# Loading the skewed position scores with one DMA per unit instead of two, in an attention and GRU kernel

## The chip, the cores and the metric

The kernel runs on one core of one Trainium2 chip. The metric is the device time of one execution in microseconds (us), smaller is better.

## The reference

The inputs are x (4 batches, 256 positions, 128 features), a side input of 16 columns per batch and a condition vector per batch. The reference computes:

```
c = gelu(x W^T + fc_bias + low-rank term of the side input + cond)
q, k, v = projections of c to 16 heads of 64
dots[i,j] = q_i . k_j / 8
pos[i,j]  = q_i . rel_emb[clip(i - j, -64, 64) + 64] / 8
x = x + softmax(dots + pos) v Wo + bo
h_t = GRU step over t = 0..255 (state 4 x 128, weights 128 x 128, conditioned gates)
x = x + top-1 mixture of 8 experts (hidden 64) applied to h
```

The change touches only how pos reaches its place. The last "x +" is in the reference as written; what matters here is that attention of all positions up to t must be done before GRU step t.

## The kernel before

Attention is cut into 16 groups: four chunks of 64 query positions (CH) times four batches. Each group has 8 units (PAIRS), a unit being two heads, whose 2 x 64 queries fill 128 partitions. There are 128 units.

For each unit there are two products on PE. `scores` (L412) multiplies q with all 256 keys. `positions` (L403) multiplies q with the 132 columns of the relative embedding, flipped; ACT copies the result into a row of 512 columns in `e_sb` (`move_e`, L673), one of four buffers (u % 4), and fills both ends with the clipped values. Row r of this table must be shifted by r columns (the distance i - j). The kernel does this shift through DRAM: SP stores a window of EW = 319 columns of 128 rows into `skew[u]` (`skew_unit`, L268 to L270, 1276 bytes for each partition), and reads it back with a row step of 318 instead of 319 elements (`unskew_unit`, L273 to L278), starting at column 63, 256 columns (1024 bytes) for each partition, into `pos[:, u, :]`. The shift starts anew for each of the two heads of a unit, at row 64, so there are two loads, one for each half of the partitions.

The order of SP's queue is written out: for unit u of group g it waits for e_ready, issues the store, then waits for the landing of the store three units earlier (BEHIND = 3) and issues its loads. The store's landing also frees the e_sb buffer that `move_e` of four units later waits for (L677). The loads of a unit raise the semaphore `pos_in[u]`, by 16 each.

DVE's `scores` (L843 to L851) waits for the product (qk_done), for pos_in[u] (L846) and for the p buffer, adds pos and takes the row minimum (L850). ACT then takes the exponential (L689), PE transposes p (L421), DVE or ACT copies it (`move_pt`, L861 or L692), PE multiplies with v (L428), DVE normalises (L873), and after the last unit of a group PE transposes and projects (`heads_apart`, `project`), DVE adds the residual (L881). Everywhere in this chain the engines work through fixed orders: on PE, unit u has `positions` of the next group, `scores`, then the transposes of unit u - 1 and the values of unit u - 2 (`unit_stages`, L468). The table e of a group is made one group ahead of its scores.

The kernel has three stages. First come the loads and k, q and v for all positions (up to about 65 us); the position tables of group 0 are made beside them (FIRST_E). Then groups 0 to 4 (EARLY = 5) run alone. Then the GRU runs for 256 steps in 16 periods of 16 steps; beside it groups 5 to 15 run, one group in each period, one unit in two steps (`window`, L961), and after these the experts' tiles with their stores of the result (L298: 128 partitions on the SBUF side; on the DRAM side four batches, 32 positions and 128 features).

Of the kernel before, what the change touches and what calls it, by code (L numbers as in the profile page):

```python
# [24 lines left out]
B, T, D = 4, 256, 128  # L25
# [5 lines left out]
CH = 64  # L31
# [6 lines left out]
EW = T + CH - 1  # L38
# [20 lines left out]
def build(nc, x, side, cond, w_cond, fc_bias, wq, wkv, wo, bo, rel,  # L59
          w_z, u_z, c_z, b_z, w_r, u_r, c_r, b_r, w_c, u_c, c_c, b_c,  # L60
          gate_w, w_gate, w_up, w_down, out):
    with ExitStack() as ctx:
        def sb(name, shape, dt=F32):
            return ctx.enter_context(nc.sbuf_tensor(name, shape, dt))

        def sem(name):
            return ctx.enter_context(nc.semaphore(name))

        bank = [ctx.enter_context(nc.psum_tensor(f"bank{i}", [128, 512], F32)) for i in range(8)]
        skew = nc.dram_tensor("skew", (PAIRS, 128, EW), F32, kind="Internal").ap()  # L70
# [39 lines left out]
        pos = sb("pos", [128, PAIRS, T])  # L110
# [52 lines left out]
        pos_in = [sem(f"pos_in{u}") for u in range(PAIRS)]  # L163
# [55 lines left out]
        def s_bank(u, beside):  # L219
            return bank[4] if beside else bank[2 + u % 2]  # L220
# [23 lines left out]
        @block.sync  # L244
        def _(sp):
            sp.dma_start(x_nat[:, :, :], x.rearrange("b (a p) d -> p (b a) d", p=128)).then_inc(ld["x"], 16)
            sp.dma_start(f_nat[:, :, :], side.rearrange("b a p r -> p (b a) r")).then_inc(ld["cond"], 16)
            for e in range(2):
                sp.dma_start(rel_nat[:, e, :], rel[0:128, :]).then_inc(ld["rel"], 16)

                sp.dma_start(rel_end[e * DH:(e + 1) * DH, 0:1], rel[2 * POS:2 * POS + 1, :].rearrange("a d -> d a")).then_inc(ld["rel"], 16)
                sp.dma_start(rel_end[e * DH:(e + 1) * DH, 1:2], rel[0:1, :].rearrange("a d -> d a")).then_inc(ld["rel"], 16)
            sp.dma_start(wo_sb[:, :, :], wo.rearrange("(u p) d -> p u d", p=128)).then_inc(ld["att"], 16)
            for k, vec in enumerate((bo, b_r, b_z, b_c)):
                sp.dma_start(cols[:, k + 1:k + 2], col(vec)).then_inc(ld["gru"], 16)
            sp.dma_start(gate_nat[:, :], gate_w).then_inc(ld["ffn"], 16)
            for j, w_ in enumerate((w_gate, w_up)):
                sp.dma_start(ffn_nat[:, j, :].rearrange("p (a d) -> p a d", a=4),
                              w_.rearrange("e n d -> (e n) d").rearrange("(a p) d -> p a d", p=128)).then_inc(ld["ffn"], 16)
            sp.dma_start(ffn_nat[:, 2, :].rearrange("p (e n) -> p e n", e=EXPERTS),  # L260
                          w_down.rearrange("e d n -> d e n")).then_inc(ld["ffn"], 16)
            for k, (w_, u_, c_) in enumerate(((w_r, u_r, c_r), (w_z, u_z, c_z), (w_c, u_c, c_c))):
                sp.dma_start(wc[:, k, :], c_).then_inc(ld["gru"], 16)
                sp.dma_start(wx[:, k, :], w_).then_inc(ld["gru"], 16)
                sp.dma_start(wu[:, k, :], u_).then_inc(ld["gru"], 16)


            def skew_unit(g, u):  # L268
                sp.wait_ge(e_ready, g * PAIRS + u + 1)
                sp.dma_start(skew[u], e_sb[:, u % 4, bass.ds(T - CH - (g // B) * CH, EW)]).then_inc(e_stored[u], 16)  # L270


            def unskew_unit(g, u):  # L273
                sp.wait_ge(e_stored[u], g * 16 + 16)
                for e in range(2):
                    src = skew[u]
                    src = bass.AP(tensor=src.tensor, offset=src.offset + e * CH * EW + CH - 1, ap=[[EW - 1, CH], [1, T]])
                    sp.dma_start(pos[e * CH:(e + 1) * CH, u, :], src).then_inc(pos_in[u], 16)  # L278

            for u in range(PAIRS):  # L280
                skew_unit(0, u)
                if u >= BEHIND:
                    unskew_unit(0, u - BEHIND)
            with sp.Fori(0, GROUPS - 1) as i:
                for u in range(PAIRS):
                    skew_unit(i + 1, u)
                    if u >= BEHIND:
                        unskew_unit(i + 1, u - BEHIND)
                    else:
                        unskew_unit(i, PAIRS - BEHIND + u)  # L290
            for u in range(PAIRS - BEHIND, PAIRS):
                unskew_unit(GROUPS - 1, u)


            with sp.Fori(0, TILES) as i:
                row = sp.snap(i * STEPS_TILE)
                sp.wait_ge(y_ok, i + 1)
                sp.dma_start(out[:, bass.ds(row, STEPS_TILE), :], y_out[:, :]).then_inc(stored, 16)  # L298
            sp.wait_ge(stored, 16 * TILES)
# [478 lines left out]
        def _(dve):  # L778
# [64 lines left out]
            def scores(g, u, first, beside=False):  # L843
                n = g * PAIRS + u
                dve.wait_ge(qk_done, n + 1)
                dve.wait_ge(pos_in[u], 32 * g + 32)  # L846
                if not (first and u < 2):
                    dve.wait_ge(p_ready, n - 1)
                dve.memset(pad[:, u % 2:u % 2 + 1], 0.0)
                dve.tensor_tensor_reduce(out=s_sb[:, u % 2, :], in0=s_bank(u, beside)[:, 0:T], in1=pos[:, u, :], scale=-SCALE,  # L850
                                         scalar=LOWEST, op0=ALU.add, op1=ALU.min, accum_out=nmax[:, u:u + 1]).then_inc(s_ready, 1)  # L851
# [32 lines left out]
            def unit_stages(g, u, first, before):  # L884
                scores(g, u, first)
                if u >= 1:
                    move_pt(g, u - 1, first)
                elif before:
                    move_pt(g - 1, PAIRS - 1, False)
                if u >= 2:  # L890
                    normalize(g, u - 2, first)
                elif before:
                    normalize(g - 1, PAIRS - 2 + u, False)
                if u == 4 and before:
                    residual(g - 1)
# [65 lines left out]
            def window(i, k, groups, tiles, last):  # L961
                g = i + EARLY
                for lag in (5, 6, 3, 2):
                    for back in range(2):
                        if not groups[back][0] or not due(k, lag) or due(k, lag)[1] != back:
                            continue
                        u = due(k, lag)[0]
                        if lag == 2:
                            scores(g - back, u, False, True)
                        elif lag == 3:  # L970
                            dve.wait_ge(p_ready, (g - back) * PAIRS + u + 1)
                            invert(u)
                        else:
                            normalize(g - back, u, False, True, (lag - 5,))
                if groups[1][0] and k == 13:
                    residual(g - 1, True)
                for tau, step in tiles_at(i, k, tiles):
                    tile_stage(tau, step)
                if k == 1 or (k == 9 and not last):
                    seed(0 if k == 9 else 1)  # L980
# [66 lines left out]
```

## Time and profile before

| | |
|---|---|
| median of 3 runs | 714.51 us (711.18 to 716.43) |
| profiled execution | 714.51 us, span 712.3 us |
| PE busy | 623.2 us, 87% |
| DVE busy | 461.2 us, 65% |
| ACT busy | 323.5 us, 45% |
| mean granted clock of PE | 0.973 |
| DMA | 43.08 MB in 47805 packets, 21.6% of 16 engines in SP's and ACT's main queue |

The span is what the profiler records between the first and the last instruction; the execution's time is 2.2 us longer. Percentages are shares of the whole span, over stages with different limits.

### The profile page before, as it was taken

The page shows a single profiled execution, that of the slowest core. Times are in us where ns is not written, and L with a number is a line of the kernel's source. Part 1 is how long each engine was busy: PE and PEld are TensorE (multiplying, and loading weights), DVE is VectorE, ACT ScalarE, POOL GpSimd, SP SyncE. Part 2 cuts the span into 40 slices and gives each one's busy share as a digit, 9 for nine tenths or more (in the row PEclk, how much of TensorE's full clock was granted, in tenths as well). Part 3 has the DMA queues.
Part 4 walks back from the last instruction along what each step waited for, and adds up shares of the span by engine and source line. Part 5 has one row for each costly group of instructions (what it writes and reads, how often), then busy time and mean ns, then how long its engine had stood idle before and what let it go on. Part 6 is the DMA issues. An engine that isn't in the chain of part 4 may idle for free.

```text
span 712.3 us, 26221 instructions
## 1 busy us (share of the span) xinstructions
PE 623.2 (87%) x7909; PEld 511.6 (72%) x7909; DVE 461.2 (65%) x3362; ACT 323.5 (45%) x1253; POOL 177.9 (25%) x789
## 2 busy tenths in 40 slices
PE   5998888879888898989898989898888889999995
PEld 3445766658778777777787877777777677777864
DVE  1434666636777777777777777777766567766763
ACT  2355666623455555455555554555442223232221
POOL 1012444402332332333332323333211011111110
PEclk8999999977999999999999999999999999999996
DMA  8022555420222222222222222222210000000000
GB/s 231 3 82 59 145 154 140 132 67 25 74 74 69 66 66 66 66 71 71 68 70 68 66 66 66 67 75 66 74 25 2 2 2 6 7 5 4 5 8 6
DMA packets 47805, 43.08 MB, mean 60 GB/s; under 512 B 9340, under 2 KB 47496, under 8 KB 47624
## 3 DMA queue, kind: packets, MB, share of 16 engines
q1 hardware_dynamic: 47168, 40.76, 21.6%
q10 hardware_dynamic: 584, 1.64, 0.7%
q8 instruction: 29, 0.48, 0.3%
q14 instruction: 24, 0.20, 0.1%
HBM read 20.95 MB, written 21.43 MB: 59 GB/s over the span
## 4 chain that ended last, share of the span: by engine, by line
PE 59%; DVE 18%; issue 13%; ACT 7%; DMA 1%; DVEq 1%; SPq 1%; ACTq 0%; POOLq 0%; POOL 0%
PE bank L627 13%; PE bank L640 13%; PE bank L428 7%; PE bank L412 7%; DVE s_sb L850 4%; DVE o_sb L873 3%; ACT hh L770 3%; PE bank L445 2%; DVE g L1001 2%; DVE q L993 2%; ACT oT L656 2%; PE bank L460 2%; PE bank L532 2%; PE bank L462 2%; PE bank L458 2%
## 5 line engine op out<-in xcount | busy, mean ns | idle before, releaser
L360 POOL COPY x_nat<-d 128x4 f32 (+1 forms) x256 | 53.5, 209 | 391.8 <-DVE d L1006 391.8
L640 PE MATMUL bank<-q,uc 128*128 128x54 f32 (+1 forms) x512 | 106.2, 289 | 43.4 <-DVE q L993 41.0
L640 PEld LDWEIGHTS bank<-q,uc 128*128 128x128 f32 x512 | 77.7, 190 | 90.5 <-DVE q L993 85.8
L627 PE MATMUL bank<-g,uw 128*128 128x54 f16 (+1 forms) x2560 | 118.9, 189 | 3.6 <-DVE g L1001 3.6
L760 ACT ACTIVATE trz<-bank 128x8 f32<-128x8 f32 x256 | 45.5, 178 | 167.5 <-PE bank L627 167.2
L627 PEld LDWEIGHTS bank<-g,uw 128*128 128x128 bf16 x2560 | 103.3, 97 | 17.0 <-DVE g L1001 7.8
L627 PE MATMUL bank<-b,uw 128*128 128x54 f16 (+1 forms) x2560 | 110.1, 188 | 0.0
L627 PEld LDWEIGHTS bank<-b,uw 128*128 128x128 bf16 x2560 | 108.1, 103 | 1.1 <-issue 0.2
L770 ACT ACTIVATE hh<-bank 128x4 f32<-128x4 f32 x256 | 44.4, 174 | 135.6 <-PE bank L640 131.2
L1001 DVE TENSOR_TENSOR g<-z,hh 128x4 f16<-128x4 f32 x256 | 41.9, 164 | 97.4 <-ACT hh L770 97.4
L325 POOL COPY qa<-qT 64x64 f32 (+1 forms) x256 | 60.6, 237 | 102.3 <-PE bank L403 63.4
L428 PE MATMUL bank<-v_sb,pt_sb 128*128 (+1 forms) x512 | 86.0, 290 | 0.1
L412 PE MATMUL bank<-kT,qb 128*128 (+1 forms) x256 | 85.3, 415 | 0.0
L656 ACT ACTIVATE e_sb<-bank 128x132 f32<-128x132 f32 (+1 forms) x256 | 83.6, 378 | 2.1 <-PE bank L403 1.9
L873 DVE TENSOR_SCALAR o_sb<-bank,rinv 64x64 f32<-64x64 f32 x256 | 72.2, 282 | 17.1 <-PE bank L436 3.6
L689 ACT ACTIVATE p_sb<-s_sb,nmax 128x256 f32<-128x256 f32 x128 | 65.0, 508 | 30.5 <-DVE nmax L850 30.2
L325 POOL COPY qb<-qT 64x64 f32 (+1 forms) x256 | 61.3, 239 | 25.8 <-POOL x_nat L360 16.1
L428 PEld LDWEIGHTS bank<-v_sb,pt_sb 128*128 128x128 f32 x512 | 66.9, 190 | 1.0 <-DVE pt_sb L861 0.3
L993 DVE SCALAR_TENSOR_TENSOR q<-trz,d 128x4 f32<-128x4 f32 x256 | 40.8, 159 | 31.7 <-ACT trz L760 25.0
L421 PE MATMUL bank<-ident,p_sb 128*128 128x128 f32 x256 | 53.4, 290 | 6.3 <-DVE o_sb L873 4.6
L850 DVE CUSTOM_DVE_ANT_0 s_sb<-bank,pos 128x256 f32<-128x256 f32 x128 | 54.3, 424 | 3.1 <-issue 1.4
L445 PE MATMUL bank<-oT,wo_sb 128*128 128x64 f32 x256 | 41.8, 291 | 13.3 <-ACT oT L656 13.3
(133 smaller groups left out, 1025.4 us busy)
## 6 DMA issues: line engine op xcount, KB each, us to landing
skew<-e_sb SPq DMA_DIRECT2D x128, 159.5 KB, 2.2
pos<-skew SPq DMA_DIRECT2D x256, 64.0 KB, 2.4
wkv_sb<-in_L_attn_Wkv ACTq DMA_DIRECT2D x1, 1024.0 KB, 8.3
x_nat<-in_x SPq DMA_DIRECT2D x1, 512.0 KB, 4.5
wq_sb<-in_L_attn_Wq ACTq DMA_DIRECT2D x1, 512.0 KB, 6.0
wo_sb<-in_L_attn_Wo SPq DMA_DIRECT2D x1, 512.0 KB, 7.5
out<-y_out SPq DMA_DIRECT2D x8, 64.0 KB
ffn_nat<-in_L_ffn_w_gate SPq DMA_DIRECT2D x1, 256.0 KB
```

Of the source, the lines that this page charges most:

```text
L325: ins = pool.tensor_copy(dst[h, u % 2, e * CH:(e + 1) * CH], qT2[h, bass.ds(n * CH, CH)])
L412: mm(s_bank(u, beside)[:, 0:T], qb[:, u % 2, :], kT2[:, bass.ds(((g % B) * PAIRS + u) * T, T)], start=True, stop=True).then_inc(qk_done, 1)
L428: ins = mm(o_bank(u, beside)[:, T:T + 128], pt_sb[:, u % 2, r * 128:(r + 1) * 128], v2[:, bass.ds((((g % B) * PAIRS + u) * 2 + r) * 128, 1 ...
L445: ins = mm(bank[5 if beside else 7][:, 0:CH], wo_sb[:, u, :], oT[:, u, :], start=(u == 0), stop=(u == PAIRS - 1))
L627: ins = mm(out_, uw[:, gate, use, j, :], operand, start=False, stop=True, skip_group_check=True)
L640: mm(c_cols(k, n), uc[:, :], st["q8"][:, now, 0:n], start=False, stop=True, skip_group_check=True).then_inc(c_pre, 1)
L656: cp = lambda o, i: act.activation(o, i, ACT.Copy)
L689: act.activation(p_sb[:, u % 2, :], s_sb[:, u % 2, :], ACT.Exp, bias=nmax[:, u:u + 1], scale=-1.0, accum_out=rsum[:, u:u + 1]).then_inc(p_ ...
L770: act.activation(st["hh"][:, now, :], c_cols(k), ACT.Tanh).then_inc(hh_ok, 1)
L850: dve.tensor_tensor_reduce(out=s_sb[:, u % 2, :], in0=s_bank(u, beside)[:, 0:T], in1=pos[:, u, :], scale=-SCALE, scalar=LOWEST, op0=ALU.ad ...
L873: ins = dve.tensor_scalar(o_sb[h, u, :], o_bank(u, beside)[h, T + e * DH:T + (e + 1) * DH], rinv[h, u:u + 1], None, ALU.mult)
L1001: dve.tensor_tensor(s["g1"], s["z8"], s["hh"], ALU.mult).then_inc(g1_ok, 1)
```

## The change

The two loads of a unit become one. Its source has an outer dimension of two halves, 64 x 319 elements apart, then 64 rows with a step of 318, then 256 columns; its destination is all 128 partitions. The unit's semaphore is now raised by 16 in all, and DVE waits for 16 per group.

```diff
             def unskew_unit(g, u):
                 sp.wait_ge(e_stored[u], g * 16 + 16)
-                for e in range(2):
-                    src = skew[u]
-                    src = bass.AP(tensor=src.tensor, offset=src.offset + e * CH * EW + CH - 1, ap=[[EW - 1, CH], [1, T]])
-                    sp.dma_start(pos[e * CH:(e + 1) * CH, u, :], src).then_inc(pos_in[u], 16)
+                src = skew[u]
+                src = bass.AP(tensor=src.tensor, offset=src.offset + CH - 1, ap=[[CH * EW, 2], [EW - 1, CH], [1, T]])
+                sp.dma_start(pos[:, u, :], src).then_inc(pos_in[u], 16)
...
             def scores(g, u, first, beside=False):
                 n = g * PAIRS + u
                 dve.wait_ge(qk_done, n + 1)
-                dve.wait_ge(pos_in[u], 32 * g + 32)
+                dve.wait_ge(pos_in[u], 16 * g + 16)
```

## Rows read from the trace of the kernel before

**Rows 1.** The page: PE's busy time, and the chain that ended last, by engine.
```profile
PE 623.2 (87%) x7909; PEld 511.6 (72%) x7909; DVE 461.2 (65%) x3362; ACT 323.5 (45%) x1253; POOL 177.9 (25%) x789
...
PE 59%; DVE 18%; issue 13%; ACT 7%; DMA 1%; DVEq 1%; SPq 1%; ACTq 0%; POOLq 0%; POOL 0%
```
**Rows 2.** The chain that ended last, 76 to 90 us: start, us, what.
```profile
80.39 0.46 SPq L278
80.89 0.60 SPq L278
...
82.65 2.34 DMA pos<-skew
...
88.35 0.15 DVE s_sb L850
```
**Rows 3.** Busy time by stretch; the two columns before GB/s: granted clock, DMA share.
```profile
77.85:95.04 17.19, 14.66 (x104) 11.90 (x103) 11.53 (x57) 10.67 (x36) 7.61 (x33) 1.00 0.57 153
...
145.70:159.00 13.30, 9.21 (x46) 7.06 (x47) 3.64 (x15) 2.66 (x8) 0.00 (x0) 0.74 0.22 55
159.00:172.00 13.00, 12.19 (x151) 11.01 (x151) 6.52 (x56) 3.14 (x17) 2.85 (x13) 0.61 0.01 1
340.50:375.10 34.60, 30.88 (x465) 27.39 (x464) 24.88 (x199) 18.84 (x77) 10.71 (x48) 1.00 0.25 68
```
**Rows 4.** SP's queue in order of time: start, us, line, DMA, count.
```profile
67.79 1.09 SPq L278 DMA_DIRECT2D pos<-skew  x2
69.10 0.41 SPq L270 DMA_DIRECT2D skew<-e_sb  x1
69.55 1.10 SPq L278 DMA_DIRECT2D pos<-skew  x2
...
137.03 1.08 SPq L278 DMA_DIRECT2D pos<-skew  x2
...
340.90 0.33 SPq L270 DMA_DIRECT2D skew<-e_sb  x1
341.28 1.08 SPq L278 DMA_DIRECT2D pos<-skew  x2
...
346.09 1.10 SPq L278 DMA_DIRECT2D pos<-skew  x2
...
349.89 1.08 SPq L278 DMA_DIRECT2D pos<-skew  x2
```
**Rows 5.** The page's DMA issues: us from issue to landing.
```profile
pos<-skew SPq DMA_DIRECT2D x256, 64.0 KB, 2.4
```
**Rows 6.** The stores of the result: duration of the issue, ns min/median/max.
```profile
L298 SPq DMA_DIRECT2D out<-y_out x8: 553/561/675, 597.6 to 709.5; - x8
```
**Rows 7.** DVE in order of time; the number in brackets is idle time before.
```profile
72.79 0.42 DVE L850 CUSTOM_DVE_ANT_0 s_sb<-bank,pos 128x256 f32<-128x256 f32 x1
...
82.29 0.06 DVE L849 MEMSET pad<- 128x1 f32 x1 [1.50 <-PE bank L412]
...
145.68 0.42 DVE L850 CUSTOM_DVE_ANT_0 s_sb<-bank,pos 128x256 f32<-128x256 f32 x1
...
355.23 0.42 DVE L850 CUSTOM_DVE_ANT_0 s_sb<-bank,pos 128x256 f32<-128x256 f32 x1
```
**Rows 8.** DMA from 340.9 to 344.5 us: the store and two loads of one unit.
```profile
DMA packets 304, 0.29 MB, mean 82 GB/s; under 512 B 48, under 2 KB 304, under 8 KB 304
```
**Rows 9.** DMA from 710.5 to 711.7 us: the last store of the result, alone.
```profile
DMA  0000011020132123323322332233233223200000
...
DMA packets 132, 0.07 MB, mean 55 GB/s; under 512 B 4, under 2 KB 132, under 8 KB 132
...
q1 hardware_dynamic: 132, 0.07, 19.1%
```
**Rows 10.** DMA from 341.5 to 342.4 us: one skewed store alone.
```profile
DMA packets 144, 0.16 MB, mean 182 GB/s; under 512 B 16, under 2 KB 144, under 8 KB 144
...
q1 hardware_dynamic: 144, 0.16, 51.7%
```
**Rows 11.** DMA from 2.9 to 3.5 us: 512-byte rows of x.
```profile
q1 hardware_dynamic: 397, 0.20, 112.3%
```
**Rows 12.** DMA from 342.5 to 343.8 us: the two loads of one unit.
```profile
DMA  0000410399195944365932353964467862200000
...
q1 hardware_dynamic: 160, 0.13, 45.5%
```
**Rows 13.** The loads' issues up to 67 us: ns min/median/max, first and last start.
```profile
L278 SPq DMA_DIRECT2D pos<-skew x10: 444/527/597, 44.6 to 56.3; - x10
```
**Rows 14.** PE at the upper clock (143 us) and at the lower (162 us).
```profile
143.29 0.60 PE L412 MATMUL bank<-kT,qb 128*128 x2
...
162.11 1.20 PE L412 MATMUL bank<-kT,qb 128*128 128x256 f32 x2
```

## The prediction

> **What bounds the kernel now.** I read the page first. PE is busy for 87% of the span and holds the largest share of the chain that ended last; SP's queue has 1% of it, DMA 1% [rows 1]. So this change can only matter where those two small shares lie. The chain over 76 to 90 us shows where: at the start of the stretch in which attention runs alone, SP's queue issues back to back, the landing of pos ends a wait, and a score follows [rows 2]. The windows give the pace. A group of eight units (eight scores) takes 17.2 to 17.7 us while attention is alone (from the score of unit 0 of one group to that of the next), with PE busy 14.66 of 17.19 us; beside the recurrence eight units take about 34.6 us, because the recurrence sets the pace [rows 3]. In the lone stretch one unit occupies SP for about 1.75 us (0.42 for the skewed store, 1.09 for the two loads, and waits and gaps between). Beside the recurrence SP issues 1.4 us and then rests about 2.5 to 3.3 [rows 4]. The two loads of a unit land 2.4 us after their issue [rows 5].
>
> **What the change removes.** One DMA issue per unit, 128 in all. Two take 1.09 us [rows 4], a skewed store, with 128 rows, 0.33 and the eight stores of the result, also 128 rows each, 0.56 [rows 6]; so SP saves about 0.5 us per unit. Beside the recurrence SP's rest hides it. In the lone stretch the part that it can give back is DVE's idle time in front of a score, 1.50 us at 82.29 [rows 7]; by the end of the stretch a score comes 8 us after its load's issue (137.03 and 145.68 [rows 4, 7]). The lower semaphore count costs nothing. The bytes and the number of 1 KB runs stay.
>
> **What it changes in the transfer.** The two old loads each name 64 partitions outermost, on both sides. The new one names 128 partitions on the SBUF side, but on the DRAM side its outermost dimension has two entries: the source cannot be merged, as the jump between the halves is 64 x 319 and not 64 x 318. Which of the two decides over how many engines the transfer is spread? Each engine taking part closes with one small packet. The store and two loads of one unit show 48 of them, 3 x 16 [rows 8]. The last store of the result has 128 partitions on the SBUF side and four batches outermost on the DRAM side, the same shape as here with 4 for 2. It shows 4 small packets, and its packets filled 19.1% of 16 engines over 1.2 us, 3.7 engine-us within some 0.9 us: four engines, two to three tenths in the busy row [rows 9]. I therefore take the smaller outer count to decide, and two engines for the new load, each with 64 runs of 1 KB where an engine now has 4 + 4.
> The Trainium skill, "DMA: Bandwidth & Descriptors", section "Why a DMA increments its semaphore by 16 and not by 1", says that the count of engines is the largest up to 16 that divides the slowest dimension of both sides, which here would be two. By that rule the trace agrees.
>
> **What one unit then costs those two engines.** The new load's packets at this depth aren't in the trace, so I bound one. The store's 1276-byte packets: 51.7% of 16 x 0.9 us = 7.44 us, less 16 small ones of about 0.01, over 128, is 57 ns [rows 10]. The 512-byte rows of x, 64 deep on each engine and from HBM as here: 112.3% of 16 x 0.6 = 10.8 us over 397, 27 ns [rows 11]. On the line between them 1024 bytes take 46.6 ns. The present loads average (45.5% of 16 x 1.3 us = 9.46, less 0.3) / 128 = 72 ns [rows 12], but they are bursts of four, and I read the excess as a wait for the first of each burst; the x rows, a deep burst, don't show it. I take 46.6, nearest in depth. The upper end is 72. The lower is 41: the x packets overlap, 112% busy, so that 46.6 / 1.12 is possible.
> A unit on the two engines: 64 x 46.6 = 2.98, the eight packets of the store that fall on each 8 x 57 = 0.46, small ones 0.02: **3.46 us**, where now it is about (9.46 + 7.44) / 16 = 1.06. Bounds: 3.1 and 5.1.
>
> **The lone stretch.** 3.46 us is twice the present pace of a unit (17.6 / 8 = 2.2), so these two engines become the bound. I count units and their loads from 0. Loads 0 to 4 (ten issues now) go out between 44.6 and 56.3 us [rows 13], while PE still makes k, q and v: 5 x 3.46 = 17.3 us of work from about 46 on, and over before 65, when the first score is due. Load 5 (group 0, unit 5) is issued at 67.79, its first packet comes 1.4 us after the issue (341.28 to the first busy slice of the loads, at 342.63 [rows 4, 12]), its last 3.0 later, its semaphore about 0.3 later: 72.5, just in time for its score at 72.79 [rows 7]. From there the engines don't rest: four e_sb buffers and the distance of three units between store and load keep three to four loads queued, and their latency hides. Loads 6 to 39 (to group 4, unit 7) follow at 3.46: 34 x 3.46 = 117.6, so load 39 lands at 190.1, and its score, now at 145.68 [rows 7], comes at about 190.3: **+44.6 us**. SP's savings drown in this. The queue behind the stalled score: DVE's copy of pt, the normalisation, and behind them PE's transposes, which wait for p, hence PE's scores of the next unit. None has a second way round.
> The tail from the last score to the first steps of the recurrence follows unchanged in its work, but not at the same clock. PE's clock was granted in full in the lone stretch; after it, where PE was busy 9.21 of 13.30 us, it fell to the lower level, 1.2 GHz, 0.74 in the mean, then 0.61, and recovered in the busy recurrence [rows 3]. With about 15 us of PE work in 27.7, PE would be busy for only 55%, so I expect the lower level before the tail too. At that level a product of scores took 1.20 us for two, and 0.60 at the upper [rows 14]. The 7.7 us of the tail that ran at full clock have about 5 us of PE work, partly serial: **+2 us** (0 to 5).
>
> **Beside the recurrence.** Loads are issued 3.8 to 4.8 us apart in the rows, 4.3 in the mean [rows 3, 4], above 3.46, so the two engines keep up at 80%. A load lands at 2.4 + 60 x 0.0466 = 5.2 us after its issue, and the score comes 13.5 us after it (the second load's, 341.28 + 0.49, to 355.23 [rows 4, 7]): 8 us of cover. A store can stand behind one load on the two engines, 3 us more, and what waits for it (its load three units on, its e_sb buffer four units on) comes 13 us later. **0.** If the unit cost 5.1 us, the cover would be gone after a few units and about 0.8 us per unit would be added over some 85 units.
>
> **Sum.** 714.51 (the profiled execution; also the median shown, over a span of 712.3) + 44.6 + 2 = **761.1 us**. About 1% is what a measurement of this kernel can tell from no change.
>
> **Rivals.**
> *The transfer still uses 16 engines* (the 128 partitions decide). Then only SP's 0.5 us per unit is left: 0 to 3 us, 1.5 of them the idle time named above, so 713.0 and not slower. For it: both sides hold 128 runs of 1 KB. Against: the store of the result, on four engines [rows 9]. It also says from where it decides: with four engines a unit would cost 32 x 46.6 + 0.48 = 2.0 us, less than the present pace of 2.2, and with two 3.46. 7%.
> The Trainium skill, "DMA: Bandwidth & Descriptors", section "Rules for kernel authors", advises one 128-partition transfer in place of two to disjoint halves; read without the shape of the source it leads to this rival's time.
> *PE takes over at the lower clock.* If PE works at 1.2 GHz through the whole lone stretch, a group's 14.66 us of PE become up to 29.3 [rows 3], above the engines' 27.7: 1.6 us more for each of 4.3 groups and a tail of 5 instead of 2, 771 us. For it: the fall at a low busy share [rows 3]. Against: part of PE's busy time is fill and waiting, which doesn't double, and being busy it would get the clock back. 14%.
> *Each packet waits as now.* 72 ns each, 5.1 us per unit: 34 x 5.1 = 173 instead of 117.6, and 0.8 x 85 = 65 beside the recurrence, about 880. Against: the 27 ns of x [rows 11]. 5%.
> *The forecast itself*, 74%, its own range 745 to 778 from 41 to 50 ns.
>
> **How the numbers follow.** 742 to 790 holds the forecast and the clock's rival, and leaves out the 16 engines and the slow packets, 12%, and a rest. Faster by over 1%: 2%; within 1%: 6% (the first rival less its best cases); slower by over 1%: 92%.
>
> **What would show it.** Right: one load of 128 KB per unit with 18 small packets per store and load instead of 48; a median landing near 5 us beside the recurrence and over 8 in the lone stretch; scores 3.4 to 3.5 us apart there, group 4's last at about 190; 34.6 us per group later. Wrong: 32 small packets per unit (16 engines) and an unchanged start of the recurrence; scores evenly later than 3.6 us apart with the DMA engines idle between (PE or the issue, not the transfer); groups beside the recurrence longer than 35 us (slow packets).

## The result, and the profile after

The kernel with one load per unit takes 752.86 us (median of 4 runs, 752.27 to 757.05) against 714.62 before: ratio 1.0554, 95% interval 1.0499 to 1.0609. The profiled execution has a span of 749.6 us, 37.3 more than before. The forecast was 761.1.

The page after, the lines that answer to [rows 1], then its DMA packets and issues:

```profile
PE 630.7 (84%) x7909; PEld 519.1 (69%) x7909; DVE 459.3 (61%) x3362; ACT 323.2 (43%) x1253; POOL 176.8 (24%) x789
...
DMA packets 43966, 43.06 MB, mean 57 GB/s; under 512 B 5501, under 2 KB 43657, under 8 KB 43785
...
PE 54%; DVE 15%; issue 11%; DMA 9%; ACT 7%; SPq 3%; DVEq 1%; ACTq 0%; POOLq 0%; POOL 0%
PE bank L626 12%; PE bank L639 12%; DMA pos<-skew 8%; PE bank L427 7%; PE bank L411 6%; DVE s_sb L849 3%; SPq L270 3%; ACT hh L769 3%; PE bank L444 2%; DVE g L1000 2%; DVE q L992 2%; ACT oT L655 2%; DVE o_sb L872 2%; PE bank L459 2%; PE bank L531 2%
...
skew<-e_sb SPq DMA_DIRECT2D x128, 159.5 KB, 2.9
pos<-skew SPq DMA_DIRECT2D x128, 128.0 KB
```

The engines run as many instructions as before; PE's 7.5 us more of busy time go with a lower mean clock, 0.959 where it was 0.973. The landing of pos, in a chain of which all DMA had 1% before, is now 8% of it. The bytes are the same (43.06 against 43.08 MB), and 3839 small packets are gone, 30 for each of 128 units. DMA over one unit of the change beside the recurrence (378.6 to 382.9 us; answers to [rows 8]):

```profile
DMA  1111499992111111001030000011201111111111
...
DMA packets 291, 0.31 MB, mean 73 GB/s; under 512 B 18, under 2 KB 291, under 8 KB 291
```

Small packets are 18 and not 48: the store still closes on 16 engines, the load on two. In the busy row the store is the short burst of nines, and the load is the long row of ones: two engines of 16 are 12%.

The stretches after, from the score of unit 0 of one group to that of the next, then the tail and one group beside the recurrence (columns as in [rows 3]):

```profile
82.62:108.28 25.66, 16.12 (x100) 13.12 (x100) 11.31 (x57) 10.65 (x36) 7.42 (x32) 0.93 0.26 93
108.28:133.96 25.68, 17.22 (x100) 13.92 (x100) 11.32 (x58) 10.65 (x36) 7.36 (x32) 0.87 0.26 92
...
182.07:195.37 13.30, 8.65 (x33) 6.62 (x33) 3.66 (x15) 2.65 (x8) 0.00 (x0) 0.52 0.22 79
...
378.00:412.60 34.60, 30.87 (x466) 27.39 (x466) 24.86 (x199) 18.83 (x77) 10.64 (x48) 1.00 0.21 68
```

A group alone takes 25.7 us where it took 17.2 to 17.7, 3.21 us per unit; beside the recurrence it takes 34.6 as before. SP's queue and DVE in the lone stretch after (answer to [rows 4, 7]); the number in brackets is DVE's idle time and what the profile takes to have ended it:

```profile
99.36 0.52 SPq L277 DMA_DIRECT2D pos<-skew  x1
99.99 2.28 SPq L270 DMA_DIRECT2D skew<-e_sb  x1
102.32 0.74 SPq L277 DMA_DIRECT2D pos<-skew  x1
103.18 2.63 SPq L270 DMA_DIRECT2D skew<-e_sb  x1
```
```profile
104.97 0.06 DVE L848 MEMSET pad<- 128x1 f32 x1 [1.82 <-PE bank L411]
...
108.21 0.06 DVE L848 MEMSET pad<- 128x1 f32 x1 [1.85 <-DMA pos<-skew]
108.28 0.42 DVE L849 CUSTOM_DVE_ANT_0 s_sb<-bank,pos 128x256 f32<-128x256 f32 x1
...
111.39 0.06 DVE L848 MEMSET pad<- 128x1 f32 x1 [1.79 <-issue]
...
182.07 0.42 DVE L849 CUSTOM_DVE_ANT_0 s_sb<-bank,pos 128x256 f32<-128x256 f32 x1
...
202.08 0.42 DVE L849 CUSTOM_DVE_ANT_0 s_sb<-bank,pos 128x256 f32<-128x256 f32 x1
```

The score at 108.28 is that of unit 16, and its load is the one issued at 99.36. The page gives no landing for pos, but the trace records when each semaphore is raised. The last increment for this load comes at 108.07, 8.7 us after the issue. For loads 6 to 39 it comes 8.6 to 9.0 us after, and the scores follow within 1 us. The profile names three different causes for the three waits of about 1.8 us shown: PE, the landing of pos, and none. All three ended 0.11 to 0.14 us after the last increment of their unit's load (at 104.86, 108.07 and 111.28), so all three were waits for pos.

SP's issue of the store, 0.42 us in [rows 4], lasts 2.3 to 2.6 in these rows and 1.7 to 2.6 in the stretch, as long as loads wait on the two engines. What holds it there was not tested.

The 37.3 us by the scores' start times (units counted from 0; 39 is the last before the recurrence, 40 the first beside it):

```
                          before            after         difference
first score               65.36             63.82         -1.5
score 0 to score 5         7.43              9.13         +1.7
score 5 to score 39       72.89            109.11        +36.2
score 39 to score 40      18.63             20.01         +1.4
score 40 to the end      548.0             547.5          -0.5
```

### The profile page after: what moved, and what is told of

It reads as the page before. It is cut to its first block, busy times and chain, and to the rows that moved or that the text cites. A ratio compares the mean times of both kernels' runs of the same rounds, so it can differ in the third digit from the quotient of the medians.

```text
span 749.6 us, 26093 instructions
## 1 busy us (share of the span) xinstructions
PE 630.7 (84%) x7909; PEld 519.1 (69%) x7909; DVE 459.3 (61%) x3362; ACT 323.2 (43%) x1253; POOL 176.8 (24%) x789
## 2 busy tenths in 40 slices
DMA packets 43966, 43.06 MB, mean 57 GB/s; under 512 B 5501, under 2 KB 43657, under 8 KB 43785
## 4 chain that ended last, share of the span: by engine, by line
PE 54%; DVE 15%; issue 11%; DMA 9%; ACT 7%; SPq 3%; DVEq 1%; ACTq 0%; POOLq 0%; POOL 0%
PE bank L626 12%; PE bank L639 12%; DMA pos<-skew 8%; PE bank L427 7%; PE bank L411 6%; DVE s_sb L849 3%; SPq L270 3%; ACT hh L769 3%; PE bank L444 2%; DVE g L1000 2%; DVE q L992 2%; ACT oT L655 2%; DVE o_sb L872 2%; PE bank L459 2%; PE bank L531 2%
## 5 line engine op out<-in xcount | busy, mean ns | idle before, releaser
L639 PE MATMUL bank<-q,uc 128*128 128x54 f32 (+1 forms) x512 | 106.3, 290 | 43.3 <-DVE q L992 40.9
L688 ACT ACTIVATE p_sb<-s_sb,nmax 128x256 f32<-128x256 f32 x128 | 65.0, 508 | 68.5 <-DVE nmax L849 68.2
L427 PE MATMUL bank<-v_sb,pt_sb 128*128 (+1 forms) x512 | 88.3, 297 | 0.1
L411 PE MATMUL bank<-kT,qb 128*128 (+1 forms) x256 | 87.9, 427 | 0.0
L427 PEld LDWEIGHTS bank<-v_sb,pt_sb 128*128 128x128 f32 x512 | 69.5, 197 | 0.8
L420 PEld LDWEIGHTS bank<-ident,p_sb 128*128 128x128 f32 x256 | 27.7, 145 | 45.3 <-ACT p_sb L688 34.6
```

What stands on the lines that cost most here:

```text
L411: mm(s_bank(u, beside)[:, 0:T], qb[:, u % 2, :], kT2[:, bass.ds(((g % B) * PAIRS + u) * T, T)], start=True, stop=True).then_inc(qk_done, 1)
L420: ins = pe.transpose(o_bank(u, beside)[:, r * 128:(r + 1) * 128], p_sb[:, u % 2, r * 128:(r + 1) * 128], ident[:, :])
L427: ins = mm(o_bank(u, beside)[:, T:T + 128], pt_sb[:, u % 2, r * 128:(r + 1) * 128], v2[:, bass.ds((((g % B) * PAIRS + u) * 2 + r) * 128, 1 ...
L639: mm(c_cols(k, n), uc[:, :], st["q8"][:, now, 0:n], start=False, stop=True, skip_group_check=True).then_inc(c_pre, 1)
L688: act.activation(p_sb[:, u % 2, :], s_sb[:, u % 2, :], ACT.Exp, bias=nmax[:, u:u + 1], scale=-1.0, accum_out=rsum[:, u:u + 1]).then_inc(p_ ...
```

## The experiments

The theory: the load's source has two entries outermost, so two engines carry it; a unit costs them 64 packets and their part of the store, more than the 2.2 us of a unit of lone attention and less than the 4.3 beside the recurrence. The rivals are in each expectation. All ratios are to the kernel before.

**One load on 16 engines (e1_one16).**
```diff
-                src = bass.AP(..., ap=[[CH * EW, 2], [EW - 1, CH], [1, T]])
+                src = bass.AP(..., ap=[[EW - 1, 2 * CH], [1, T]])
```


> One load per unit as in the change, but its source is 128 rows with one step of 318 elements, so that 128 is the outermost dimension on both sides. The rows of the second head (partitions 64 to 127) then come from wrong columns of the table; bytes, runs of 1 KB, issues and waits are those of the change. Theory (two engines carry the change's load and become the bound): 48 small packets become 32 per unit, 16 engines, scores of group 0 to 4 as before, 711 to 715 us. Rival (a single load of 128 KB is late in itself: one landing for both heads, SP held up at the next store): about 752 us.

Measured: 716.26 us, ratio 0.9998 (0.9965 to 1.0031). DMA over one unit (341.5 to 345 us):

```profile
DMA packets 288, 0.29 MB, mean 84 GB/s; under 512 B 32, under 2 KB 288, under 8 KB 288
```

32 small packets, 16 for the store and 16 for the load. One line of the access pattern, with the same bytes and rows of the same length, takes all of the loss away; a single load of 128 KB isn't late in itself. It also prices what the change set out to save: with an issue less per unit, the time is the same within 0.35%. DVE's idle time that the prediction had given to SP's issues [rows 7] is still there:

```profile
82.22 0.06 DVE L848 MEMSET pad<- 128x1 f32 x1 [1.50 <-PE bank L411]
```

**One load only beside the recurrence (e2_late), and only ahead of it (e3_early).** Both kernels hold both forms of the load, and SP's loop over groups is split, so that the form changes after the load of group 5, unit 4 (lines shortened here):
```diff
+                if one:
+                    src = bass.AP(..., ap=[[CH * EW, 2], [EW - 1, CH], [1, T]])
+                    sp.dma_start(pos[:, u, :], src).then_inc(pos_in[u], 32)
+                else:
                     for e in range(2):
...
-            with sp.Fori(0, GROUPS - 1) as i:
+            for lo, hi, one in ((0, EARLY, early), (EARLY, GROUPS - 1, late)):
+                with sp.Fori(lo, hi) as i:
```


> Two loads per unit as before up to group 5, unit 4 (the loads issued before the recurrence starts), one load per unit, as in the change, for all later ones. Theory (the two engines keep up beside the recurrence, where a load has 8 us of cover): 713 to 716 us, 34.6 us per group, and a load's landing about 5 us after its issue. Rival (part of the loss comes from beside the recurrence): over 718 us.

> The converse: one load per unit, as in the change, up to group 5, unit 4, two loads per unit after it. Theory: all of the loss, 751 to 755 us, scores 3.2 us apart in groups 1 to 4. Rival (the loss is shared between the stretches): 735 to 748 us.

Measured: e2_late 717.8 us, ratio 1.0016 (0.9984 to 1.0049); e3_early 755.65 us, ratio 1.0587 (1.0521 to 1.0652), as large as that of the whole change. The median of e2_late is above the 713 to 716 us expected, and its interval leaves room for a loss of up to 0.5%; the windows are sharper. A group beside the recurrence in e2_late, with the single load, and a lone group in e3_early:

```profile
375.40:410.00 34.60, 30.84 (x465) 27.37 (x464) 24.87 (x198) 18.87 (x77) 10.71 (x48) 1.00 0.21 68
```
```profile
83.00:108.70 25.70, 16.11 (x100) 13.10 (x100) 11.35 (x58) 10.65 (x36) 7.45 (x33) 0.93 0.26 93
```

From score 5 to score 39 it is 72.96 us in e2_late, 72.89 before and 109.11 in e3_early. The loss lies in the lone stretch; beside the recurrence the slow load is covered, though it lands 5.9 us after its issue (median) and not 5.

**Half the bytes, the same two engines (e4_half).**
```diff
-                src = bass.AP(..., ap=[[CH * EW, 2], [EW - 1, CH], [1, T]])
-                sp.dma_start(pos[:, u, :], src)
+                src = bass.AP(..., ap=[[CH * EW, 2], [EW - 1, CH], [1, T // 2]])
+                sp.dma_start(pos[:, u, 0:T // 2], src)
```
The columns that are not loaded are set to zero once, on POOL (not shown).

> The change's load, still 128 rows on two engines, but only the first 128 of the 256 columns: 512 bytes per row instead of 1024; the other half of pos is zero, so half of the position scores are left out. Theory (the two engines are bound by the time of their packets, 24 to 27 ns for 512 bytes as in the rows of x): 64 x 25 + 0.42 = 2.0 us per unit, under the 2.2 of the pace before, so 712 to 720 us. Rival (the number of rows per engine or their issue sets the pace, not the bytes): 3.2 us per unit and about 752 us.

Measured: 716.23 us, ratio 1.0020 (0.9991 to 1.0049). The rows per engine and the issues are those of the change, so neither is the bound. DMA from 101.2 to 102.0 us, the load alone in its two engines:

```profile
DMA packets 68, 0.03 MB, mean 44 GB/s; under 512 B 0, under 2 KB 68, under 8 KB 68
```

34 packets per engine in 0.8 us, 23.5 ns each, and from the first packet of a load to its last 24 (a slice also counts the packets in flight at its edges).

**Four engines (e5_one4).** In place of the change's source:
```diff
+                src = bass.AP(..., ap=[[32 * (EW - 1) + 1, 4], [EW - 1, 32], [1, T]])
```


> The change's single load with four entries in the source's outermost dimension, 32 rows of step 318 in each (the starts of the four parts are 1 element off that step, so that they stay a dimension of their own; three of the four parts then read wrong columns). Theory (the source's outer count sets the number of engines; each packet of 1 KB costs an engine 43.7 ns, the store 0.42 us per unit): four engines, 20 small packets per unit instead of 18, 32 x 43.7 + 0.42 = 1.8 us per unit, under the pace before of 2.2, so 713 to 718 us. Rival (any outer count under 16 falls back to the same slow way): 750 us.

Measured: 717.09 us, ratio 1.0010 (0.9982 to 1.0038). DMA over one unit (379 to 382.2 us, the end of a store that began just before, and the load):

```profile
DMA  8930000059001050400000112222222222222110
...
DMA packets 194, 0.19 MB, mean 59 GB/s; under 512 B 20, under 2 KB 194, under 8 KB 194
```

20 small packets, 16 and 4, and a row of twos: four engines, and none of the loss.

**Three quarters of the bytes on two engines (e7_768).** As e4_half, with 192 columns for T // 2.

> The change's load on two engines with 192 of the 256 columns, 768 bytes per row (the last quarter of pos is zero, so a quarter of the position scores is left out). Theory: the packet costs an engine what lies between 25 ns (512 bytes, read in the half-row run) and 43.7 (1024 bytes, read in the change's trace), 34.4 ns, so 64 x 34.4 + 0.42 = 2.6 us per unit, above 2.2: the loss is 34 x 2.62 - 72.9 = 16 us plus about 1 in the tail, 729 to 735 us, with scores of groups 1 to 4 2.6 us apart. Rival (the loss comes on at a threshold of another kind and not with the engines' time): near 715 or near 752.

Measured: 732.7 us, ratio 1.0215 (1.0170 to 1.0259). DMA from 105.2 to 106.3 us, and a lone group:

```profile
DMA packets 66, 0.05 MB, mean 46 GB/s; under 512 B 0, under 2 KB 66, under 8 KB 66
```
```profile
94.80:115.60 20.80, 15.94 (x109) 12.63 (x107) 12.45 (x63) 11.44 (x40) 8.33 (x37) 1.00 0.30 102
```

2.60 us per unit, against 2.62 expected; the slice holds 33 packets per engine in 1.1 us, 33 ns each, and from the first packet of a load to its last it is 35. From score 39 before (145.68) to that of this run (162.72) it is 17.0 us. The loss grows with the engines' time above 2.2 us.

**One engine (e8_one1).** All of pos is also set to zero once, on POOL (not shown).
```diff
-                src = bass.AP(..., ap=[[CH * EW, 2], [EW - 1, CH], [1, T]])
-                sp.dma_start(pos[:, u, :], src)
+                src = bass.AP(..., ap=[[EW - 1, 127], [1, T]])
+                sp.dma_start(pos[0:127, u, :], src)
```


> One load per unit of 127 rows with one step of 318, 127 partitions (the last partition's position scores are left out, and the second head's rows come from wrong columns). 127 has no divisor up to 16 but 1, so one engine should carry it. Theory: 17 small packets per unit, 127 x 43.7 + 0.42 = 5.97 us per unit, now above the recurrence's 4.33 us per unit too: the last score of group 4 at about 285 us, groups beside the recurrence 47 to 48 us instead of 34.6, 950 to 1010 us in all. Rival (beside the recurrence the loads are covered whatever their engines): 850 to 880.

Measured: 986.88 us, ratio 1.3765 (1.3686 to 1.3844). DMA from 102 to 105 us; a lone group and one beside the recurrence; and two of DVE's rows:

```profile
DMA packets 69, 0.07 MB, mean 24 GB/s; under 512 B 0, under 2 KB 69, under 8 KB 69
```
```profile
107.00:154.60 47.60, 21.97 (x100) 17.32 (x100) 11.19 (x60) 10.68 (x36) 7.48 (x32) 0.68 0.14 50
390.00:437.60 47.60, 35.20 (x465) 31.52 (x465) 24.79 (x203) 18.87 (x76) 11.18 (x51) 0.89 0.14 49
```
```profile
279.24 0.42 DVE L852 CUSTOM_DVE_ANT_0 s_sb<-bank,pos 128x256 f32<-128x256 f32 x1
285.19 0.42 DVE L852 CUSTOM_DVE_ANT_0 s_sb<-bank,pos 128x256 f32<-128x256 f32 x1
```

From 380 to 400 us there are 51 small packets for three stores and three loads, 17 per unit as expected. 69 packets in 3 us are 43.5 ns each; scores come 5.95 us apart (expected 5.97), the last lone one at 285.19 (about 285). Both stretches now have the same pace, 47.6 us for eight units: once the unit costs the engine more than 4.3 us, the recurrence waits too.

## Why the prediction was right, and where it was not

**The number of engines: right.** The change shows 18 small packets per unit, the variants with 16 and 4 entries outermost 32 and 20, and with 16 or 4 the loss is gone. The Trainium skill, "DMA: Bandwidth & Descriptors", section "Why a DMA increments its semaphore by 16 and not by 1", has the count as the largest one up to 16 that divides the slowest dimension of both sides; the runs agree, down to 127 rows on one engine (43.5 ns for each packet in turn).

**The place: right.** 36.2 of the 37.3 us lie between scores 5 and 39, and e3_early alone brings the whole loss. Beside the recurrence it is 0, as said, and the limit of that statement, 4.3 us per unit, was crossed in e8_one1.

**The price of a unit: mis-sized.** The step is "64 x 46.6 = 2.98, the eight packets of the store that fall on each 8 x 57 = 0.46, small ones 0.02: 3.46 us". It measured 3.21. A packet of 1 KB starts every 43.5 ns (e8_one1), 2.78 for 64, and what is left for the store is 0.43. Over 34 units that is 8.5 us, about the 8.2 by which the forecast was too high; the smaller misses below nearly cancel. I had read how long a packet lasts, which the line between two sizes gives well (46 ns in the median after), and took it for the distance between two packets; they overlap by a few per cent. The lower bound of the prediction, from the overlap of the x rows, was below it. The line between 27 and 57 ns also gives 47.1 for 1024 bytes and not 46.6; with that the forecast would have been about 1 us higher still.

**The first queued load: missed.** I let load 5 land 4.7 us after its issue, just in time. It landed 6.5 us after (66.25 to 72.77), and its score came at 72.95; from score 0 on that is 1.7 us more than before. That 72.77 is still close to the 72.5 of the prediction is luck: in this execution the load was issued 1.5 us earlier than before. DMA from 68.2 to 71.4 us after:

```profile
DMA  7200908000000000000010111111110111149999
GB/s 252 80 0 0 38 13 13 0 0 0 0 0 0 0 0 0 0 0 0 26 51 26 51 51 51 51 51 51 51 51 26 51 51 51 51 147 386 386 402 376
```

The load's first few packets come at 68.5, 2.3 us after the issue and not 1.4. Then each of the two engines spends 1.1 to 1.2 us on a single packet (the row counts it where it starts), until the even row begins at 69.8. Why was not tried. Beside the recurrence a load lands 6.1 us after its issue (median) and not 5.2, so 6.6 to 7.8 us of the cover of 8 are left, and that miss costs nothing.

**The tail: right in size.** +1.4 us against +2. The clock was 0.52 in the mean there (182.07 to 195.37) where it was 0.74 before; that this is the cause is argued from these rows and not tested.

**Queue depth: about right.** The prediction had three to four loads queued and landings over 8 us after the issue in the lone stretch. They land 8.6 to 9.0 us after. At 3.21 us per unit that is nearly three loads under way at a time, and the two engines go from one load to the next with only the eight packets of a store between. The longer issue of the store was not foreseen; it set no pace, as the engines never waited.

**The rivals.** 16 engines: not so, and its price of 1.5 us was wrong as well, since the 1.50 us stay when SP issues one load less (e1_one16), and the row names PE's product as what ended them, not pos. PE at the lower clock: the clock did fall in parts of the lone stretch (0.93 and 0.87 in the mean), but PE was busy for 16.12 and 17.22 of 25.7 us and each score followed its load's landing. Slow packets: no; the present loads of [rows 12] have a median of 46 ns under the mean of 72, so the excess sits in a few long packets of each burst, as I had read it.

No version beats the kernel before: the single load on 16 engines has a ratio of 0.9998, so a layout with correct data for it was not built.

## What to carry to other kernels

Before two DMAs are merged, look at the outermost dimension of both sides of the result: here 2 on the DRAM side put 128 KB on two of 16 engines, and in the profile of the kernel before, the store of the result with four entries outermost and four small packets told it in advance. Then price the transfer per unit of work on the engines that carry it and compare it with the pace of each stage: 3.21 us cost 36 us over the 34 units that take 2.2, and nothing where a unit takes 4.3. The issue saved here, on a queue that wasn't the bound, brought nothing that could be measured. Where the profile names a releaser for a wait, compare it with the time at which the semaphore was raised: here it named PE for a wait that pos ended.

## What the runs showed of the hardware that was not expected

On a busy engine the time from the start of one packet to the start of the next is a little shorter than a packet lasts (43.5 ns against 46 for 1024 bytes, 24 against 27 for 512), and it is nearly linear in the bytes: 24 ns for 512 bytes, 33 to 35 for 768, 43.5 for 1024, with one or two engines at work on the load. SP's issue of a store gets longer when earlier loads still wait on few engines: it took 0.33 us beside the recurrence, 1.7 to 2.6 in the lone stretch, and up to 5.4 with one engine.
